# One of three additions of a softmax's probabilities, moved from GpSimd to VectorE

## The diff under test

GpSimd's `other_sums` loses its second addition, and VectorE gets it, as `add_sums(u - 1)`, in its unit u between the second maximum and the extras ahead of the third. It waits until both of GpSimd's sums of unit u - 1 are there (`part_sums`). The operands, their shape (128x1024 floats, two inputs and the output in SBUF) and the semaphore that it raises stay the same.

```diff
--- before.py
+++ after.py
@@ -786,6 +786,12 @@
                                   turned.unsqueeze(1).to_broadcast([P, TB, P]),
                                   pick[:, :].unsqueeze(2).to_broadcast([P, TB, P]), ALU.mult).then_inc(shift_ready, 1)
 
+            def add_sums(u):
+                par = u % 2
+                dve.wait_ge(part_sums, 2 * u + 2)
+                dve.tensor_tensor(psums[:, par, :, :], psums[:, par, :, :], psums[:, 2, :, :], ALU.add)\
+                   .then_inc(sums_ready, 1)
+
             def invert(u):
                 dve.wait_ge(guess_ready, u + 1)
                 if u >= 1:
@@ -805,6 +811,8 @@
                     add_share(u - 2)
                 if more:
                     maximum(u + 1, 1)
+                if u >= 1:
+                    add_sums(u - 1)
                 if u in (10, 18, 26):
                     base_variances((u - 10) // 8)
                 if u in (12, 19, 27):
@@ -999,9 +1007,6 @@
                     pool.wait_ge(sums_ready, u)
                 pool.tensor_tensor(psums[:, 2, :, :], probs[:, par, 2, :, :], probs[:, par, 3, :, :], ALU.add)\
                     .then_inc(part_sums, 1)
-                pool.wait_ge(part_sums, 2 * u + 2)
-                pool.tensor_tensor(psums[:, par, :, :], psums[:, par, :, :], psums[:, 2, :, :], ALU.add)\
-                    .then_inc(sums_ready, 1)
 
             def unit(u):
                 if u >= 2:
```

## The computation

```python
q = (h @ Wq).reshape(b, s, H, DH)          # H = 16 heads, DH = 64
k = (h @ Wk).reshape(b, s, H, DH)
v = (h @ Wv).reshape(b, s, H, DH)
scores = jnp.einsum('bind,bjnd->bijn', q, k) * SCALE
probs = jax.nn.softmax(scores, axis=2)
attn_vec = jnp.einsum('bijn,bjnd->bind', probs, v).reshape(b, s, H * DH)
return _layer_norm(h + attn_vec @ Wo, gamma, beta)
...
probs = softmax(xf @ router_w.T)           # 8 experts, the best 2 kept and scaled to a sum of 1
y = sum over the two of  prob * ((silu(x @ gate + gate_b) * (x @ up + up_b)) @ down + down_b)
```

## Baseline

| | |
|---|---|
| median of 3 runs | 619.71 us |
| profiled execution | 622.18 us, of which the span of the trace is 620.4 us |
| mean granted clock of TensorE | 0.949 of 2.4 GHz |
| busy | TensorE 539.5 us (87%), GpSimd 398.4 (64%), VectorE 370.7 (60%), ScalarE 316.6 (51%) |
| L781, VectorE maxima | 128 of 1224 ns mean, 156.6 us |
| L992, L1000, L1003, GpSimd additions | 32 of 2368 ns, 31 of 2490, 31 of 2358: 75.8, 77.2 and 73.1 us |
| L985, GpSimd normalisation | 32 of 1404 ns, 44.9 us |
| L380, TensorE values | 512, 124.2 us |
| L390, TensorE denominators | 124, 32.8 us |

### Its profile

How to read it: one execution, slowest core, us unless ns; L and a number is a source line. 1 busy time by engine, 2 the same in 40 slices (tenths; PEclk the granted TensorE clock), 3 DMA queues, 4 the chain that set the end, 5 groups by cost and what they waited for, 6 DMA issues and landing times. The chain is left out here.

```text
span 620.4 us, 8430 instructions
## 1 busy us (share of the span) xinstructions
PE 539.5 (87%) x3046; PEld 329.9 (53%) x3046; DVE 370.7 (60%) x576; ACT 316.6 (51%) x469; POOL 398.4 (64%) x315
## 2 busy tenths in 40 slices
PE   3978989999999997879598986999999988989771
PEld 2644545555556654446255545888865544444431
DVE  4576888555687864526285556564435567885314
ACT  2544555555665654425254545444446667646462
POOL 3546566666767868888968896000029999999900
PEclk9988999999999999969988987999999999989795
DMA  9900000000000020000000001222101111112200
GB/s 272 138 18 17 18 18 17 18 1 1 1 1 1 1 68 2 0 14 22 26 10 26 22 22 52 67 72 76 53 25 18 18 17 18 17 18 35 51 0 17
DMA packets 32044, 19.98 MB, mean 32 GB/s; under 512 B 2506, under 2 KB 31108, under 8 KB 32004
## 3 DMA queue, kind: packets, MB, share of 16 engines
q1 hardware_dynamic: 26228, 14.71, 9.5%
q0 software_dynamic: 5632, 4.21, 3.9%
q10 hardware_dynamic: 144, 0.52, 0.2%
HBM read 11.08 MB, written 8.36 MB: 31 GB/s over the span
## 5 line engine op out<-in xcount | busy, mean ns | idle before, releaser
L781 DVE TENSOR_REDUCE q_top<-psum 128x2 f32<-128x1024 f32 x128 | 156.6, 1224 | 102.0 <-PE psum L353 100.5
L629 ACT ACTIVATE probs<-psum 128x1024 f32<-128x1024 f32 x128 | 126.9, 1022 | 47.0 <-PE psum L372 43.8
L380 PE MATMUL psum<-probs,v_now 128*64 128x512 f32 x512 | 124.2, 629 | 3.5 <-ACT probs L629 3.5
L992 POOL TENSOR_TENSOR psums<-probs 128x1024 f32<-128x1024 f32 x32 | 75.8, 2368 | 79.9 <-ACT probs L629 79.9
L618 ACT ACTIVATE o_raw<-psum 128x512 f32<-128x512 f32 x32 | 19.1, 598 | 151.1 <-PE psum L380 151.1
L1000 POOL TENSOR_TENSOR psums<-probs 128x1024 f32<-128x1024 f32 x31 | 77.2, 2490 | 0.0
L1003 POOL TENSOR_TENSOR psums<-psums 128x1024 f32<-128x1024 f32 x31 | 73.1, 2358 | 2.4
L380 PEld LDWEIGHTS psum<-probs,v_now 128*64 128x64 f32 x512 | 35.9, 144 | 72.7 <-issue 72.2
L985 POOL TENSOR_TENSOR o_norm<-o_raw,inverse 128x512 f32<-128x512 f32 x32 | 44.9, 1404 | 41.8 <-issue 31.2
L353 PE MATMUL psum<-k_hi,q_hi 64*128 64x512 f32 x256 | 61.3, 473 | 7.9 <-DVE q_top L781 6.6
L408 PE MATMUL psum<-wo_sb,o_norm 128*128 128x128 f32 x256 | 40.8, 309 | 29.3 <-POOL o_norm L985 29.3
(11 more groups left out here) (190 smaller groups left out, 983.7 us busy)
## 6 DMA issues: line engine op xcount, KB each, us to landing
xs_sorted<-psums SPq DMA_DIRECT2D x10, 258.0 KB, 7.6
xs_in<-xs_sorted SPq DMA_DIRECT2D x10, 258.0 KB, 2.9
ys_sorted<-stage SPq DMA_DIRECT2D x39, 64.0 KB, 1.5
rest<-in_L_attn_h_dram SPq DMA_DIRECT2D x4, 256.0 KB, 5.6
stage<-in_L_ffn_gate_w_dram SPq DMA_DIRECT2D x8, 128.0 KB, 2.0
stage<-in_L_ffn_up_w_dram SPq DMA_DIRECT2D x8, 128.0 KB, 2.1
wd<-in_L_ffn_down_w_dram SPq DMA_DIRECT2D x2, 512.0 KB, 4.7
out_dram<-rest SPq DMA_DIRECT2D x4, 256.0 KB, 2.3
```

The source lines that it names most:

```text
L380: mm = pe.matmul(o_psum[DH * h:DH * h + DH, :], v_now[:, kt, at:at + DH], probs[:, par, kt, h, :], start=(kt == 0), stop=(kt == TB - 1))
L629: act.activation(probs[:, u % 2, kt, :, :], psum[:, bank:bank + 2, :], ACT.Exp, scale=SCALE)\
L781: dve.tensor_reduce(tops[:, :, qt], psum[:, mx_bank:mx_bank + 2, :], AX.X, ALU.max).then_inc(top_ready, 1)
L992: pool.tensor_tensor(psums[:, par, :, :], probs[:, par, 0, :, :], probs[:, par, 1, :, :], ALU.add)\
```

## A guess before measuring

TensorE bounded units 8 to 13, GpSimd many later ones. A loss of 3.2 us, then gains of 0.2 early, 10.1 in units 14 to 22 and 5.3 after the experts, gave 12.4: 607.3 us, range 600 to 614.

## Timing with the edit

The edit saved 1.0% of the run time.

The changed kernel takes 614.01 us in the median of 4 runs (611.68 to 614.48), beside 619.64 (619.33 to 620.91, 4 runs) before: a ratio of 0.9898, 95% interval 0.9869 to 0.9926. It is 1% faster (5.6 us), by less than half of the 12.4 us of the sum: 6.7 us above the forecast of 607.3, and on the upper end of the range of 600 to 614. The profiled execution took 614.48 us, its span is 612.7.

The account below looks back on a forecast made before the run.

Parts of the forecast that it names:

- The bounds of the units, and the 14.8 of the gather units: TensorE bounds units 8 to 13 at 13.1 us; after the experts GpSimd bounds, and ScalarE limits gains to 14.8.
- The length of the addition: VectorE's 128x1024 addition from SBUF to SBUF was taken as 1.2 us, with an upper end of 2.4.
- The collision: VectorE's two-input addition waits for GpSimd's first-sum, denominators start 0.8 us late; units 5 to 8 lose 3.2 us together.
- GpSimd's last first-sum, now moved up into the slot of L1003: In free unit 14 the first-sum ends at 231.88, the addition runs 231.9 to 233.1 and costs nothing.
- units 9 to 13 still 13.1: Sign in the profile after: units 9 to 13 keep TensorE's floor of 13.1 us, with no loss.
- rival C: The addition waits for the first-sum in every unit, free ones too; some 11 us slower, 631; chance 0.06.
- The 0.7 to spare: In a free unit the addition ends at 233.1 and the denominators start at 233.84, leaving 0.7 us.
- GpSimd's start held behind VectorE: First scatter or gather behind the addition charged 0.9 us, small additions of units 14 and 15 charged 1.1.
- The difference taken off the median: The gain of 12.4 us, from a span of 620.4, was subtracted from the median 619.71, giving 607.3.
- half-clock stretches: TensorE at half clock after waiting: 1.4 us gain counted in unit 22, 1.2 in unit 29.
- Unit 31, 1.1 us: Unit 31, after the experts, was to gain 1.1 us; the tail, using partial sums, 0.
- rival B: Little comes through: nearer floors, clock falls, late denominators delaying ScalarE's chain; gain 5.9 us, 613.8; chance 0.16.

Follow-up runs that it names:

- the run with one load: Late-only VectorE additions, unit 17's sums on TensorE, plus one ScalarE table load after the experts for Ln and Exp; 589.75 us against 603.62 without the load.

## Review

### Why the prediction was right or wrong

- **The bounds of the units, and the 14.8 of the gather units**: right. The gather units 24 to 26 fell to 14.81 (27 to 29 took 15.43, 14.02 and 14.41), and units 23 to 30 gave 4.55 for 4.2. That ScalarE's loads were the next bound, the run with one load shows. Units 15 to 22 gave 9.2 for 8.8, but with some luck: units 17 and 19 gave 1.6 and 0.75 where I had 2.1 and 1.5, unit 22 gave 2.0 where I had 0.8.
- **The length of the addition**: right, 1.215 us when alone. The Trainium skill (VectorE: DVE Perf Modes, The TRN2 errata) gives (N+151)/0.96 ns for an fp32 `tensor_tensor`, which makes an estimate of 1.224 us for 1024; the trace agrees within 1%.
- **The collision**: right in kind. One input runs through at 1.21 us, two wait for the end of GpSimd's instruction, and 1.08 us more. Units 5 to 8 lost 3.0 for 3.2.
- **"GpSimd's last first-sum, now moved up into the slot of L1003"**: this step failed. In the free units the first-sum can't start before ScalarE's second Exp, 0.85 us into the freed slot. The addition then collides there too; units 9 to 13 lost 0.49 each, 2.4 in all, where the sum had nothing, and unit 14 kept 0.3 of the 1.3. By the forecast's own sign ("units 9 to 13 still 13.1", and wrong "if free units grow (C)") it was wrong here. It is rival C's mechanism: units 5 to 13 lost 5.45 us where C had 9 and the forecast 3.2. It came at an addition of 1.2 us, not 1.9, because I had let only the addition's length decide, and not the first-sum's own wait; and it did not come in the gather units, where C had 8 more. The 0.7 to spare was there, but 1.2 of waiting took more than that. Unit 14, from which I read, also flattered the case: there the maximum and the first-sum would have ended together (231.86 and 231.88). In unit 11 of the kernel before, the slot of L1003 ends at 192.45, 0.44 behind the maximum's end at 192.01. That alone would have cost nothing, since an addition done 1.08 later, at 193.53, is still ahead of L390 at 194.00.
- **GpSimd's start held behind VectorE**: 0.8 to 1.0 us at a gather or a small addition, where I had charged 0.9 and 1.1. Here the Trainium skill (SBUF — State Buffer, Who interferes with whom) infers that a `tensor_tensor` leaves descriptor generation alone; by L1151's 2.36 for 1.55 us, one that starts behind such an addition is held.
- **The difference taken off the median**: the profiled execution of before was 2.5 us above its median, the one after 0.5. Of 7.7 us between the spans 5.6 are left between the medians. I had counted 2.6 us of gain on half-clock stretches of that one execution, 1.4 in unit 22 and 1.2 in unit 29. The run with only the early additions on VectorE, whose code is that of before from unit 14 on, tells what they were worth. It has no half clock in unit 22 and takes 1.7 us less there and over the experts together, so that gain belongs to the execution and not to the change. It has a granted clock of 1.00 in unit 29 too, and unit 29 still takes 15.68 us, for 15.77 before: that stretch cost about nothing in a unit in which GpSimd was busy 14.56 us. The start, 1.06 us later in the profile after, differs by up to 2.4 us (55.75 to 58.19) between the profiled kernels whose code up to there is that of before.
- **Unit 31, 1.1 us**: not there. From its share to the end the profile of after takes 0.24 us more; the cause stays open.
- **The range** reached just far enough: the time is 614.01 us for an upper end of 614, and is nearer to rival B's 613.8 than to the 607.3. B's mechanism is not what happened: it had the gather units at 15.3 or more, and they came to 14.8. What was missing came from units 9 to 14, from unit 31, and from the one execution that the sum was read from. So that the time lies at B's is luck.

### What to carry to other kernels

An instruction taken off a queue does not leave a slot that the next one can simply fill: look up what that one waits for, because the removed work had covered it. When work moves from GpSimd to VectorE, the two hold each other up by more than a semaphore: count SBUF inputs, and see what GpSimd is doing at that moment. And move it only where the first engine is late; the same addition cost 5.5 us in units 5 to 13, and from unit 14 to unit 30 the change won 14.1 in the two profiles.

### What the runs showed of the hardware

A VectorE addition with both inputs in SBUF that starts during a GpSimd addition ends 1.07 to 1.09 us after that one, however long it has to wait (up to 3.33 us in all), while GpSimd's 2.36 us, begun first, don't change. The other way about, GpSimd is held: a small addition right behind took 1.39 instead of 0.40 us, an indirect DMA's issue 2.36 instead of 1.55, and in unit 27, where VectorE's addition came first, the first-sum took 3.29 instead of 2.36. A reduction of one SBUF input, at the same place, took 1.21 us, and the first-sum beside it 2.37 to 2.46.

One SBUF input is no safeguard for every VectorE instruction, though. In the kernel before, a copy of 4 columns, 0.16 or 0.17 us in its nine other instances, took 2.30 and ended with GpSimd's addition:

```profile
378.86 2.34 POOL L1000 TENSOR_TENSOR psums<-probs 128x1024 f32<-128x1024 f32 x1
378.92 2.30 DVE L910 COPY wcol<-xs_in 128x4 f32<-128x4 f32 x1
```

After the experts ScalarE loaded a table before each of Ln and Exp, at 1.28 us a load; one load of a set that holds both ended this, as the Trainium skill says it should (ScalarE: Activation LUTs, Table sets: the hidden batching unit).
